# Reordering one half-batch's attention among the other half's routed layers

## What was changed

The loops over halves are split into functions and called in another order. On TensorE, the turn, queries and keys of half 0 stand between the two routed layers of half 1; values and scores of half 0 stand between the second layer and its output rows; then come queries of half 1, the weighted sums of half 0, values and scores of half 1, and the weighted sums of half 1. VectorE and ScalarE follow that order, with the third norm of half 0 now ahead of the softmax of half 1. `scores` and `probs` get places of their own, and the clearing of `probs` no longer waits for the last routed sum. No arithmetic is changed.

```diff
-        scores = view(7 * K, [TILES, D])
-        probs = view(8 * K, [TILES, P])
+        scores = view(11 * K, [TILES, D])
+        probs = view(12 * K, [TILES, P])
# GpSimd
-            pool.wait_ge(sem("ffn_sum"), FFN_STEPS * 2)
             pool.memset(probs, 0.0).then_inc(sem("probs_cleared"), 1)
# ScalarE: the order of the calls (the bodies are those of before)
+            for l in range(NL):
+                ffn_relu(0, l)
+            layernorm_part(3, HALF_TILES[0])
+            ffn_relu(1, 0)
+            act.wait_ge(sem("h_turned0"), 2)
+            act.activation(hT[:, 0:HALF], banks(4, 6, D), ACT.Copy).then_inc(sem("hT_a"), 1)
+            take_q(0)
+            ffn_relu(1, 1)
+            take_v(0)
+            exp_scores(0)
+            layernorm_part(4, HALF_TILES[1])
+            act.wait_ge(sem("moe_loaded"), MOE_LOADS * 16)
+            act.wait_ge(sem("ffn_mm"), FFN_STEPS * 2)
+            act.activation(w1s[:, 0], w1[:], ACT.Copy).then_inc(sem("w1_high"), 1)
+            take_q(1)
+            layernorm_part(5, HALF_TILES[0])
+            take_v(1)
+            exp_scores(1)
+            act.activation(w2s[:, :, 0:D], w2[:], ACT.Copy).then_inc(sem("w2_high"), 1)
             for hf in range(2):
                 hs_ = slice(hf * HALF, (hf + 1) * HALF)
-                layernorm_part(5 + hf, HALF_TILES[hf])
+                if hf:
+                    layernorm_part(6, HALF_TILES[1])
# TensorE
+            pe.wait_ge(sem("routed_loaded0"), GROUPS // 2 * 16)
+            for l in range(NL):
+                ffn_layer(0, l)
+            ffn_out(0)
+            pe.wait_ge(sem("routed_loaded1"), GROUPS // 2 * 16)
+            pe.wait_ge(sem("attn_loaded"), 2 * 16)
+            ffn_layer(1, 0)
+            queries(0)
+            ffn_layer(1, 1)
+            values_and_scores(0)
+            ffn_out(1)
+            queries(1)
+            mix_values(0)
+            values_and_scores(1)
+            mix_values(1)
# VectorE
+            for l in range(NL):
+                ffn_add(0, l)
+            ln2(0)
             dve.wait_ge(sem("attn_loaded"), 2 * 16)
+            ffn_add(1, 0)
             take_k(0)
+            ffn_add(1, 1)
             shift_scores(0)
+            ln2(1)
+            scale_v(0)
             dve.wait_ge(sem("h_turned1"), 2)
             dve.tensor_copy(hT[:, HALF:TOK], banks(6, 8, D)).then_inc(sem("hT_b"), 1)
-            scale_v(0)
             take_k(1)
+            ln3(0)
 
             dve.wait_ge(sem("w1_high"), 1)
             dve.tensor_tensor(w1s[:, 1], w1[:], w1s[:, 0].bitcast(F32), ALU.subtract).then_inc(sem("w1_low"), 1)
             shift_scores(1)
             scale_v(1)
-            for hf in range(2):
-                ts = HALF_TILES[hf]
-                dve.wait_ge(sem("rows_done"), 5 + hf)
-                link(dve.tensor_tensor(centered[:, ts], half_rows(4 + 2 * hf), h[:, ts], ALU.add))
-                layernorm(5 + hf, h[:, ts], "ln3_ready", hf + 1, ts)
+            ln3(1)
```

More of the change, by code:

```diff
@@ L666, in _, with ffn_relu, take_q, take_v @@
                    .then_inc(sem("ffn_first"), 1)
-            for hf in range(2):
[L668 to L682, removed]
+            def ffn_relu(hf, l):
+                for q in range(2):
+                    c = 2 * hf + q
+                    act.wait_ge(sem("ffn_sum"), (hf * NL + l) * 2 + q + 1)
+                    act.activation(ff[(l + 1) % 2][:, c * BANK:(c + 1) * BANK], fsum[:, c * BANK:(c + 1) * BANK],
+                                   ACT.Relu, bias=bs[:, l:l + 1]).then_inc(sem("ffn_act"), 1)
+            def take_q(hf):
                 act.wait_ge(sem("qk_done"), hf + 1)
-                act.activation(qT[:, hs_], banks(2 * hf, 2 * hf + 2, D), ACT.Copy).then_inc(sem("q_ready"), 1)
+                act.activation(qT[:, hf * HALF:(hf + 1) * HALF], banks(2 * hf, 2 * hf + 2, D), ACT.Copy)\
+                   .then_inc(sem("q_ready"), 1)
+            def take_v(hf):
                 act.wait_ge(sem("v_done"), hf + 1)
                 act.activation(v[:, HALF_TILES[hf]], half_rows(2 * hf), ACT.Copy).then_inc(sem("v_ready"), 1)
+            def exp_scores(hf):
                 act.wait_ge(sem("scores_shifted"), hf + 1)
@@ L954, in _, with ffn_layer, ffn_out @@
                       .then_inc(sem("ffn_in"), 1)
[L955 to L968, removed]
+            def ffn_layer(hf, l):
+                for c in range(2 * hf, 2 * hf + 2):
+                    if l == 0:
+                        pe.wait_ge(sem("ffn_first"), c + 1)
+                    else:
+                        pe.wait_ge(sem("ffn_act"), (hf * NL + l - 1) * 2 + c % 2 + 1)
+                    for q in range(BANK // GT):
+                        g = c * (BANK // GT) + q
+                        mm = pe.matmul(ps[:, c, q * GT:(q + 1) * GT], wsel[:, hf, l, g - hf * (GROUPS // 2), :],
+                                       ff[l % 2][:, g * GT:(g + 1) * GT], start=True, stop=True)
+                    mm.then_inc(sem("ffn_mm"), 1)
+            def ffn_out(hf):
                 pe.wait_ge(sem("ffn_act"), (hf + 1) * NL * 2)
@@ L973, in _, with queries @@
                 mm.then_inc(sem("rows_done"), 1)
-            pe.wait_ge(sem("attn_loaded"), 2 * 16)
-            for hf in range(2):
+            def queries(hf):
                 pe.wait_ge(sem("ln2_ready"), hf + 1)
@@ L985, in _, with values_and_scores @@
                 mm.then_inc(sem("qk_done"), 1)
+            def values_and_scores(hf):
                 pe.wait_ge(sem("q_ready"), hf + 1)
@@ L997, in _, with mix_values @@
                 mm.then_inc(sem("scores_done"), 1)
-            for hf in range(2):
+            def mix_values(hf):
                 pe.wait_ge(sem("probs_ready"), 2 * hf + 2)
@@ L1293, in _, with ffn_add, ln2 @@
             dve.tensor_copy(hT[:, HALF:TOK], banks(6, 8, D)).then_inc(sem("hT_b"), 1)
-            for hf in range(2):
-                ts = HALF_TILES[hf]
[L1296 to L1312, removed]
+            def ffn_add(hf, l):
+                for q in range(2):
+                    c = 2 * hf + q
+                    cs = slice(c * BANK, (c + 1) * BANK)
+                    n = (hf * NL + l) * 2 + q + 1
+                    if l == 0:
+                        dve.wait_ge(sem("ffn_first"), c + 1)
+                    else:
+                        dve.wait_ge(sem("ffn_act"), (hf * NL + l - 1) * 2 + q + 1)
+                    link(dve.tensor_tensor(fsum[:, cs].rearrange("p (g t) -> p g t", t=GT),
+                                           ff[l % 2][:, cs].rearrange("p (g t) -> p g t", t=GT),
+                                           group_bias[:, l, c * (BANK // GT):(c + 1) * (BANK // GT)].unsqueeze(2)
+                                           .broadcast_to([HID, BANK // GT, GT]), ALU.add))
+                    dve.wait_ge(sem("ffn_mm"), n)
+                    dve.tensor_tensor(fsum[:, cs], ps[:, c, :], fsum[:, cs], ALU.add).then_inc(sem("ffn_sum"), 1)
+            def ln2(hf):
+                ts = HALF_TILES[hf]
                 dve.wait_ge(sem("rows_done"), 3 + hf)
@@ L1316, in _, with ln3 @@
                 layernorm(3 + hf, h[:, ts], "ln2_ready", hf + 1, ts)
+            def ln3(hf):
+                ts = HALF_TILES[hf]
+                dve.wait_ge(sem("rows_done"), 5 + hf)
+                link(dve.tensor_tensor(centered[:, ts], half_rows(4 + 2 * hf), h[:, ts], ALU.add))
+                layernorm(5 + hf, h[:, ts], "ln3_ready", hf + 1, ts)
             def take_k(hf):
```

## What the kernel has to compute

```python
# routed feed-forward: hidden width 128, 2 layers, a route per group of 32 tokens
h = relu(x @ Wi.T + bi)
for l in range(2):
    shared = h @ Ws[l].T + bs[l]
    routed = h @ Wr[l, route].T + br[l, route]
    h = relu(shared + routed + h)
x = layernorm(x + h @ Wo.T + bo)                       # the second norm

# attention of each sequence over its own 64 tokens
q, k, v = x @ Wq.T, x @ Wk.T, x @ Wv.T
s = (q @ k.T - (1 - mask) * 1e10) / sqrt(64)
x = layernorm(x + softmax(s, axis=1) @ v)              # the third norm
```

## Where the time went without the edit

| | |
|---|---|
| Median of three runs (lowest to highest) | 630.19 us (626.85 to 631.48) |
| Profiled execution: its own time, its span | 629.79 us, 627.7 us |
| TensorE matmul busy, share of the span | 511.5 us, 81% |
| VectorE, ScalarE, GpSimd busy | 418.3, 306.2, 312.2 us |
| Routed layers of half 0; of half 1 (start to end) | 377.3 to 404.8; 409.9 to 437.4 us |
| Scores of half 0 end; of half 1 end | 456.3; 470.6 us |
| Third norm of half 0 written; of half 1 written | 484.4; 491.2 us |
| Granted TensorE clock from 350 to 500 us | 0.50 of full speed (1.2 GHz) |

### Its profile

One profiled execution on the slowest core, in us unless ns is written; L12 is line 12 of the kernel. 1 busy time (PEld: TensorE's weight loads), 2 busy tenths in 40 slices (PEclk: granted clock), 3 DMA queues, 4 the chain that ended last, 5 costly groups with the idle time before them and its releaser, 6 DMA issues.

```text
span 627.7 us, 7208 instructions
## 1 busy us (share of the span) xinstructions
PE 511.5 (81%) x2236; PEld 391.7 (62%) x2236; DVE 418.3 (67%) x501; ACT 306.2 (49%) x559; POOL 312.2 (50%) x229
## 2 busy tenths in 40 slices
PE   0999987493889989989998889898885559999920
PEld 0888875231566767766777849898655536656620
DVE  6576767806889988988994551132357657768756
ACT  4367754247648548448430131111242339989921
POOL 7469899701988998898894010000002005545500
PEclk9999999556698997997999555555555559999975
DMA  7912000016323423322330523000000000000001
GB/s 128 282 34 34 2 1 0 0 43 232 85 84 104 149 85 115 137 85 102 149 119 22 129 84 86 16 1 0 0 1 0 2 0 0 2 0 0 0 0 33
DMA packets 27856, 36.84 MB, mean 59 GB/s; under 512 B 7154, under 2 KB 24754, under 8 KB 25138
## 3 DMA queue, kind: packets, MB, share of 16 engines
q1 hardware_dynamic: 27106, 36.06, 18.9%
q10 hardware_dynamic: 720, 0.40, 0.5%
HBM read 33.70 MB, written 2.75 MB: 58 GB/s over the span
## 4 chain that ended last, share of the span: by engine, by line
PE 51%; issue 21%; POOL 13%; DVE 10%; ACT 2%; DMA 1%; ACTq 0%; POOLq 0%; DVEq 0%
PE ps L853 19%; PE ps L966 9%; POOL hx L472 6%; PE ps L870 5%; PE ps L764 4%; POOL arena L375 3%; PE ps L943 2%; PE ps L775 2%; PE ps L861 1%; PE ps L953 1%; POOL arena L384 1%; PE ps L804 1%; PE ps L808 1%; DVE arena L1180 1%; DMA tmask<-in_tmask 1%
## 5 line engine op out<-in xcount | busy, mean ns | idle before, releaser
L610 ACT ACTIVATE arena<-arena,Aneg 128x252 f32<-128x252 f32 x256 | 102.6, 492 | 17.0 <-DVE scanbufs L1266 12.8
L442 POOL TENSOR_TENSOR scanbufs<-scanbufs,arena 128x1024 f32<-128x1024 f32 x32 | 75.7, 2365 | 47.2 <-DVE scanbufs L1266 47.2
L472 POOL TENSOR_TENSOR hx<-arena,hx 128x512 fp32r<-128x512 f32 x32 | 41.3, 1290 | 81.6 <-ACT hx L737 81.6
L1266 DVE TENSOR_TENSOR_SCAN wsel<-arena,ps 128x1024 f32<-128x1024 f32 x32 | 72.5, 2265 | 10.5 <-PE ps L853 10.3
L442 POOL TENSOR_TENSOR wsel<-wsel,arena 128x1024 f32<-128x1024 f32 x32 | 76.9, 2403 | 4.2 <-DVE wsel L1266 4.2
L1266 DVE TENSOR_TENSOR_SCAN scanbufs<-arena,ps 128x1024 f32<-128x1024 f32 x32 | 72.6, 2269 | 4.1 <-PE ps L870 3.9
L764 PE MATMUL ps<-blockdiag,features 128*128 128x256 f32 x256 | 62.7, 391 | 15.1 <-DVE blockdiag L1159 15.1
L764 PEld LDWEIGHTS ps<-blockdiag,features 128*128 128x128 f32 x256 | 50.3, 197 | 22.3 <-issue 15.0
L853 PE MATMUL ps<-scanbufs,ident 128*128 128x256 f32 x256 | 64.1, 407 | 0.0
L853 PEld LDWEIGHTS ps<-scanbufs,ident 128*128 128x128 f32 x256 | 51.5, 205 | 14.3 <-issue 7.0
L853 PE MATMUL ps<-wsel,ident 128*128 128x256 f32 x256 | 58.9, 383 | 0.0
(11 more groups left out here) (203 smaller groups left out, 822.4 us busy)
## 6 DMA issues: line engine op xcount, KB each, us to landing
arena<-C_rows SPq DMA_DIRECT2D x16, 1024.0 KB, 4.9
wsel<-joint SPq DMA_DIRECT2D x64, 128.0 KB, 2.7
features<-in_xr SPq DMA_DIRECT2D x8, 256.0 KB, 5.4
arena<-in_WrT SPq DMA_DIRECT2D x1, 2048.0 KB, 8.2
joint<-arena SPq DMA_DIRECT2D x1, 2048.0 KB, 7.3
w<-in_w SPq DMA_DIRECT2D x3, 512.0 KB, 5.2
arena<-in_x SPq DMA_DIRECT2D x1, 1024.0 KB, 8.4
out_h<-h SPq DMA_DIRECT2D x2, 256.0 KB, 2.6
```

The costliest lines, as they stand in the source:

```text
L442: pool.tensor_tensor(x, x, c, ALU.mult).then_inc(sem(f"hC_ready{d}"), 1)
L472: pool.tensor_tensor(hx[:, n % 4, 1], hg[:, n % 4], hx[:, n % 4, 0].bitcast(F32), ALU.subtract)\
L610: ins = act.activation(decay[d][o % 2][:, :, n, lo:lo + L - 1], src[:, :, lo:lo + L - 1], ACT.Exp, scale=Aneg[:, d, e * STATES + n:e * STA ...
L1266: dve.tensor_tensor_scan(h_, a, x, 0.0, ALU.mult, ALU.add).then_inc(sem(f"scanned{d}"), 1)
```

## Expected

The prediction took the kernel, from routed layers to third norm, as a chain paced by TensorE at the 0.50 clock with pauses for other engines; exposed minus covered pauses summed to +3.8 to +5.5 us, giving 635.2 us, range 631 to 639.5.

## Measured

The edit cost 0.82% of the run time.

The kernel takes 634.86 us after the change (632.57 to 635.98), against 630.17 us before in the same comparison. The ratio is 1.0082, with a 95% interval of 1.0055 to 1.0109: slower by 3.5 to 6.9 us. The profiled execution took 634.38 us with a span of 632.6 us.

The account below looks back on a forecast made before the run.

Parts of the forecast that it names:

- The uncovered norm costs 5.6 us of waiting, and 0.5 for a table load: Half 1's second norm: TensorE has nothing left to do and waits 5.6 us, plus about 0.5 us for ScalarE's table reload.
- The waits for the last Relu and for half 0's queries and keys are covered: TensorE's pauses for the last Relu (1.61 us) and for half 0's queries and keys (1.51 us) get covered by moved work.
- The weighted sums of half 0 ahead of half 1's scores cost 3.7 us less a covered wait of 1.5: On TensorE, half 0's sums (3.67 us) delay half 1's scores but cover half 1's queries-and-keys pause (about 1.5 us).
- From half 1's scores on, 20.7 us become 19.3, or 21 if GpSimd's subtraction meets a VectorE operation: From half 1's scores to the last third norm: 20.7 us becomes 19.3, or 21 if GpSimd holds up VectorE.
- The early third norm of half 0 takes 6 us off the end, which the sums and the `w1s` subtraction give back: Stage end: half 0's early norm saves 6 us, but the exposed weighted sums and `w1s` subtraction give that back.
- What follows is unchanged and only starts later: After the last third norm: the experts are unchanged and start later by the sum, 3.8 to 5.5 us.
- strongest way to a faster kernel: Half 1's softmax and norm run without stalls, ScalarE's reloads hide, TensorE's queue absorbs half the exposed norm: about 628 us.

## Afterwards

### Why the prediction was right in its sum, and where its steps missed

The main cause of the loss is that the second layer norm of half 1, which ran beside TensorE's attention work of half 0 before the change, ran with nothing beside it afterwards: TensorE stood idle for 6.01 us. Of the 4.77 us that the stage from the routed layers to the last third norm lost, 2.89 lie in the stretch with this norm and 1.88 behind it. With the output rows of half 1 put back ahead of the values and scores of half 0, and the norm back ahead of that softmax, the idle time vanished, the stage went from 91.07 to 87.34 us (86.30 before the change), and the kernel took 630.78 us, against 634.86 with the change and 630.17 before it (630.75 in the comparison of this run). A second, smaller cause is the order behind the queries of half 1: with that part alone put back to what it was before the change, the stage took 89.15 us and the kernel 633.34 us.

The prediction gave 635.2 us and put the loss at 3.8 to 5.5 us; the stage lost 4.77 and the kernel 4.69 (the ratio 1.0082 is 5.2 us). Step by step:

- *The uncovered norm costs 5.6 us of waiting, and 0.5 for a table load.* Held: 6.01 us. Against 5.60 us before, the norm itself took 5.86: the root waited 0.5 us for the 1.28 us table load, but the square, which before had waited for a copy on ScalarE, started 0.26 us sooner. That the term came out within 0.1 us is in part luck: this 0.26 us and the 0.15 us of handing over to and from TensorE were not in it, and nearly cancel. Of the table load the Trainium skill says, in "ScalarE: Activation LUTs", section "What ACT_TABLE_LOAD costs", that it takes about 1.28 us and that a drain of 1.38 us goes with it, 2.66 in all. This trace agrees on the load but not on the sum: 1.31 us passed from the square's end to the root's start, 0.5 of them on the path.
- *The waits for the last Relu and for half 0's queries and keys are covered.* Held: they were 1.61 and 1.51 us, and 6.01 - 1.61 - 1.51 = 2.89 us is what the stretch up to half 1's queries grew by, to within the 0.1 us by which another wait changed. This is the trade of the front: one wait for a Relu and one for a copy hidden, for one wait of a whole norm.
- *The weighted sums of half 0 ahead of half 1's scores cost 3.7 us less a covered wait of 1.5.* Held: the stretch from half 1's queries to the end of its scores grew by 2.09 us, from 10.79 to 12.88, and with the order behind the queries put back it fell again to 10.73.
- *From half 1's scores on, 20.7 us become 19.3, or 21 if GpSimd's subtraction meets a VectorE operation.* The mechanism held; the terms were some 0.5 us too long. GpSimd's subtraction met the scaling of half 1's values and stretched it to 2.45 us, and the stretch took 20.46. With the subtraction started only after the scaling, the scaling took 0.69 us, the stage fell by 1.75 us and this stretch took 18.70. The 21 also adds up wrongly: the stretching from 0.69 to 2.82 us that it rests on is 2.13 us, which makes it 21.4 and the top of the sum +5.9. Of this meeting the Trainium skill says, in "GPSIMD Engine Reference", section "1. Specifications", that GpSimd's path to SBUF is shared with VectorE and contended by VectorE instructions with two SBUF inputs; the scaling is one, and the run agrees for this subtraction (0.69 against 2.45 us).
- *The early third norm of half 0 takes 6 us off the end, which the sums and the `w1s` subtraction give back.* Held: that norm had taken 5.89 us ahead of half 1's, and afterwards the scores waited 2.15 us for the subtraction and the last norm 3.90 us for the weighted sums; with 0.37 us less of stretching by GpSimd the stretch gained 0.21 us in all. The subtraction of 2.29 us, moved behind the scaling, gave back 2.00 us and not all of it, because VectorE then waited for the scores.
- *What follows is unchanged and only starts later.* Missed: from the last third norm to the end took 135.43 us, not 136.46. In the profiled execution after the change TensorE's clock was at full speed when the experts began. By luck that 1.03 us was hidden in the total by 1.16 us that the part ahead of the stage took longer.

The prediction's strongest way to a faster kernel, 628 us, needed the norm to be half absorbed by work queued on TensorE. The rows show none: 6.01 us idle, with the next instruction in the queue waiting for `h`. Nor do its own terms give 628: half of 5.6 us and the 0.5 us reload taken off the 5.2 us, with 19.3 for 20.7 us at the end, come to 630 or 631. That the change's idea can pay in its front is shown by the same run that covered the norm: its stretch up to half 1's queries took 53.50 us, 1.34 less than before the change, because only the wait of 1.51 us for the copies was covered and nothing uncovered. The changed order behind the queries gave that back (33.84 us, against 31.46 before). That front with the order of before behind it was not run.

### What to carry to other kernels

When work of one half is moved to fill the gaps of another, ask first which wait it was already filling: here short waits of 1.5 us were covered with work that had hidden a norm of 5.6 us. Sum the waits of the chain in both orders, stretch by stretch; the busy shares hardly changed, and the order of a few calls was worth 3.7 us. Put work that nobody waits for yet (here two subtractions, worth 2.00 and 1.75 us of the stage, each moved alone) where its engine idles, and away from another engine's short critical operation.

### What the runs showed of the hardware

GpSimd's two-input subtraction stretched a VectorE operation of 0.69 us to 2.45 us, but GpSimd's clearing of 128x1536 (1.38 us) beside VectorE's subtraction of `w1s` left it at 2.29 us, against 2.28 alone.

The clock moved between nearly equal executions. In slices of 2 us (TensorE busy, granted clock, DMA share, GB/s), after the change, as the experts begin:

```profile
516.00:518.00 2.00, 0.68 (x4) 0.90 0.00 0
518.00:520.00 2.00, 1.10 (x4) 0.96 0.00 0
520.00:522.00 2.00, 2.00 (x7) 0.50 0.00 0
522.00:524.00 2.00, 2.00 (x7) 0.69 0.00 0
524.00:526.00 2.00, 2.00 (x8) 1.00 0.00 0
```

The clock rose to full speed (2.4 GHz) at about 516.4 us, at the end of 3.51 us of matmuls without a gap. It stayed there while TensorE idled for 2.23 us ahead of the experts, fell back to half (1.2 GHz) under work at about 519.8 us, and rose for good at about 523 us. Before the change it stayed at 0.50 through the like matmuls (3.65 us) and the like idle time of 2.26 us, until about 518.5 us, and the first pair of expert matmuls took 1.22 us instead of 0.73. The run with the norm covered had the early rise too, and 135.49 us from the last norm to the end; the other three did not, and took 136.66 to 136.78 us. Most of the difference lies behind the experts' start: 113.7 us from there to the end in the two executions with the early rise, 114.6 to 114.9 in the four without. That the clock is the reason is not shown by more than these six executions; what decides the rise was not tried and stays open. It goes with 1.0 to 1.4 us here.
